# Silu gating, hid_lo on GpSimd and constant lags in the expert loop of a small vision transformer layer

**Trace summary.** How to read it: one execution, slowest core, us unless ns; L and a number is a source line. 1 busy time by engine, 2 the same in 40 slices (tenths; PEclk the granted TensorE clock), 3 DMA queues, 4 the chain that set the end, 5 groups by cost and what they waited for, 6 DMA issues and landing times.

```text
span 128.9 us, 2792 instructions
## 1 busy us (share of the span) xinstructions
PE 116.3 (90%) x955; PEld 107.7 (84%) x955; DVE 109.2 (85%) x268; ACT 70.9 (55%) x164; POOL 90.9 (70%) x93
## 2 busy tenths in 40 slices
PE   6978989998999999999798997899999989999740
PEld 2557979998899998899798996799999979999640
DVE  5999598979967487799889799989998999697971
ACT  4495537837566667776465555346645454456510
POOL 7799956992999767955087979945778987765100
PEclk9999999999999999999999999999999999999995
DMA  3999900016164443000000000000000000000012
GB/s 86 358 405 328 392 33 5 0 30 196 19 188 136 112 117 112 0 5 0 0 3 0 8 0 0 0 0 5 0 0 0 5 0 5 0 0 0 0 61 80
DMA packets 4159, 8.66 MB, mean 67 GB/s; under 512 B 442, under 2 KB 1418, under 8 KB 4146
## 3 DMA queue, kind: packets, MB, share of 16 engines
q1 hardware_dynamic: 4146, 8.50, 20.5%
HBM read 8.04 MB, written 0.45 MB: 66 GB/s over the span
## 4 chain that ended last, share of the span: by engine, by line
PE 59%; DVE 20%; issue 7%; POOL 5%; DMA 3%; ACT 2%; DVEq 1%; SPq 1%; POOLq 0%
PE bank L1148 17%; PE bank L1191 11%; PE bank L1010 7%; DVE hid_lo L873 5%; PE bank L1063 4%; PE bank L975 4%; PE bank L1047 4%; DVE hid L864 3%; DMA we_raw<-w_emb 3%; PE bank L1088 3%; PE bank L1074 2%; PE bank L1171 2%; POOL we_sb L356 2%; POOL we_sb L358 1%; POOL probs L402 1%
## 5 line engine op out<-in xcount | busy, mean ns | idle before, releaser
L419 POOL TENSOR_TENSOR sig_w<-sig,spread 128x256 f32<-128x256 f32 (+1 forms) x24 | 22.9, 954 | 16.0 <-DVE hid L864 6.6
L575 ACT ACTIVATE sig<-gate 128x256 f32<-128x256 f32 (+1 forms) x24 | 10.8, 451 | 21.5 <-DVE gate L841 21.5
L390 POOL TENSOR_TENSOR experts_lo<-stage,experts_hi 128x704 fp32r<-128x704 f32 x12 | 20.2, 1688 | 1.6 <-ACT experts_hi L496 1.6
L426 POOL TENSOR_TENSOR glu<-sig_w,gate 128x256 f32<-128x256 f32 (+1 forms) x22 | 19.7, 895 | 1.7
L1191 PE MATMUL bank<-experts_hi,hid_hi 128*128 128x192 f32 (+1 forms) x60 | 16.6, 277 | 2.7 <-DVE hid_lo L873 2.7
L873 DVE TENSOR_TENSOR hid_lo<-hid,hid_hi 128x256 fp32r<-128x256 f32 (+1 forms) x24 | 17.3, 732 | 0.1
L1191 PE MATMUL bank<-experts_hi,hid_lo 128*128 128x192 f32 (+1 forms) x60 | 16.2, 270 | 0.0
L1191 PE MATMUL bank<-experts_lo,hid_hi 128*128 128x192 f32 (+1 forms) x60 | 16.2, 270 | 0.0
L1148 PE MATMUL bank<-h_ahi,experts_hi 128*128 128x256 f32 (+1 forms) x48 | 15.0, 313 | 0.0
L841 DVE TENSOR_SCALAR gate<-bank,sm 128x256 f32<-128x256 f32 (+1 forms) x24 | 12.4, 518 | 3.0 <-PE bank L1148 2.9
L566 ACT ACTIVATE hid_hi<-hid 128x256 fp32r<-128x256 f32 (+1 forms) x24 | 10.7, 451 | 7.0 <-DVE hid L864 6.5
(11 more groups left out here) (165 smaller groups left out, 347.7 us busy)
## 6 DMA issues: line engine op xcount, KB each, us to landing
stage<-w_experts SPq DMA_DIRECT2D x12, 352.0 KB, 3.2
x_raw<-x_t SPq DMA_DIRECT2D x6, 296.0 KB, 4.9
we_raw<-w_emb SPq DMA_DIRECT2D x1, 480.0 KB, 4.1
wqk_raw<-w_qk SPq DMA_DIRECT2D x1, 384.0 KB, 6.1
out<-result SPq DMA_DIRECT2D x2, 192.0 KB, 2.0
sm<-small SPq DMA_DIRECT2D x1, 271.5 KB, 6.3
sel_raw<-sel SPq DMA_DIRECT2D x1, 240.0 KB
wv_raw<-w_v SPq DMA_DIRECT2D x1, 192.0 KB, 6.7
```

What stands on the lines that cost most here:

```text
L390: pool.tensor_tensor(experts_lo[:, lot, cols], stage[:, k % STAGES, :], experts_hi[:, lot, cols].bitcast(F32), ALU.subtract).then_inc(spli ...
L419: pool.tensor_tensor(sig_w[:, r, 0:n], sig[:, r, 0:n], spread[:, r, 0:n], ALU.mult)\
L426: pool.tensor_tensor(glu[:, r, 0:n], sig_w[:, r, 0:n], gate[:, u % GU_RING, 0:n], ALU.mult)\
L575: act.activation(sig[:, u % RING, 0:n], gate[:, u % GU_RING, 0:n], ACT.Sigmoid, scale=ALPHA)\
```

**Timings so far.**

- time, median of three runs: 130.41 us (130.33 to 131.38)
- profiled execution: 130.72 us
- its span: 128.9 us
- PE busy: 116.3 us (90%)
- DVE busy: 109.2 us (85%)
- POOL busy: 90.9 us (70%)
- ACT busy: 70.9 us (55%)

**Task.**

```python
logits = jnp.einsum('bsh,he->bse', hidden_states, Wr) + br
topk_vals, topk_idx = jax.lax.top_k(logits, TOP_K)          # TOP_K = 2
router_scores = jax.nn.softmax(topk_vals, axis=-1)
gu = jnp.einsum('bsh,ehf->bsef', hidden_states, Wgu) + bgu
gu = jnp.minimum(gu, LIMIT)                                 # LIMIT = 7.0
gate = gu[..., :I]
up = jnp.maximum(gu[..., I:], -LIMIT)
glu = gate * jax.nn.sigmoid(gate * ALPHA)                   # ALPHA = 1.702
activated = (up + 1.0) * glu
down = jnp.einsum('bsei,eih->bseh', activated, Wd) + bd
sel = jnp.take_along_axis(down, topk_idx[..., None], axis=2)
output = jnp.sum(sel * router_scores[..., None], axis=2)
```

**Patch.** ScalarE computes `silu = (ALPHA gate) * sigmoid(ALPHA gate)` in place of the sigmoid, and the spread shares are scaled by 1/ALPHA, so that GpSimd does one product for each unit instead of two. GpSimd does hid_lo for 22 units, VectorE for the last two. The softmax of two scores is written with tanh. The lags no longer change in the loop but for its last units; spread lags by three units, down by six to the end. The rings have seven places and lie outside of the attention's scope. The first route and the transposes of the second part's h1 come at unit 2 instead of 1.

```diff
-            GU_RING, RING = 5, 5
+        GU_RING, RING = 7, 7
...
-        SPREAD = (2, 2, (8, 16))
-        HIDDEN = (4, 4, (8, 13, 18))
-        LO = (5, 5, (9, 14, 19))
-        DOWN = (6, 6, (10, 15, 20))
+        SPREAD = (3, 3, (22, 23))
+        HIDDEN = (4, 4, (23, 24))
+        LO = (4, 4, (23, 24))
+        DOWN = (6, 6, ())
...
-        GLU_ON_DVE = 2
+        LO_ON_DVE = 2
...
@@ gpsimd
-            for u, (part, t) in enumerate(units):
-                n = part_range(part)[1]
+            def weighted(u):
+                n = part_range(units[u][0])[1]
                 r = u % RING
-                pool.wait_ge(sig_done, u + 1)
+                pool.wait_ge(silu_done, u + 1)
                 pool.wait_ge(spread_done, u + 1)
                 if u >= RING:
-                    pool.wait_ge(glu_done, u - RING + 1)
-                pool.tensor_tensor(sig_w[:, r, 0:n], sig[:, r, 0:n], spread[:, r, 0:n], ALU.mult)\
-                    .then_inc(sigw_done, 1)
-                if u >= UNITS - GLU_ON_DVE:
-                    continue
-                pool.wait_ge(sigw_done, u + 1)
+                    pool.wait_ge(hid_done, u - RING + 1)
+                pool.tensor_tensor(glu[:, r, 0:n], silu[:, r, 0:n], spread[:, r, 0:n], ALU.mult)\
+                    .then_inc(glu_done, 1)
+
+            def hidden_lo(u):
+                n = part_range(units[u][0])[1]
+                r = u % RING
+                pool.wait_ge(hid_hi_done, u + 1)
                 if u >= RING:
-                    pool.wait_ge(hid_done, u - RING + 1)
-                pool.tensor_tensor(glu[:, r, 0:n], sig_w[:, r, 0:n], gate[:, u % GU_RING, 0:n], ALU.mult)\
-                    .then_inc(glu_done, 1)
+                    pool.wait_ge(down_ps, tiles_down(u - RING))
+                pool.tensor_tensor(hid_lo[:, r, 0:n], hid[:, r, 0:n], hid_hi[:, r, 0:n].bitcast(F32),
+                                   ALU.subtract).then_inc(hid_lo_done, 1)
+
+            for u in range(LAST_STEP):
+                for v in due(u, SPREAD):
+                    weighted(v)
+                for v in due(u, LO):
+                    if v < UNITS - LO_ON_DVE:
+                        hidden_lo(v)
@@ scalar
-                for k, sign in ((0, 1.0), (1, -1.0)):
-                    act.activation(share[:, k, a:b], gap[:, a:b], ACT.Sigmoid, scale=sign).then_inc(share_done, 1)
+                act.activation(half_gap[:, a:b], gap[:, a:b], ACT.Tanh, scale=0.5).then_inc(half_gap_done, 1)
+                act.wait_ge(half_gap_done, part + 1)
+                for k, sign in ((0, 0.5), (1, -0.5)):
+                    act.activation(share[:, k, a:b], half_gap[:, a:b], ACT.Copy, bias=0.5, scale=sign)\
+                        .then_inc(share_done, 1)
...
-                    act.activation(sig[:, u % RING, 0:n], gate[:, u % GU_RING, 0:n], ACT.Sigmoid, scale=ALPHA)\
-                        .then_inc(sig_done, 1)
-                if u == 1:
+                    act.activation(silu[:, u % RING, 0:n], gate[:, u % GU_RING, 0:n], ACT.Silu, scale=ALPHA)\
+                        .then_inc(silu_done, 1)
+                if u == 2:
                     route_rounded(0)
...
-                    act.activation(spread[:, v % RING, 0:n], bank[spread_bank(v)][:, 0:n], ACT.Copy)\
+                    act.activation(spread[:, v % RING, 0:n], bank[spread_bank(v)][:, 0:n], ACT.Copy,
+                                   scale=1.0 / ALPHA)\
                         .then_inc(spread_done, 1)
@@ vector
-                if u >= UNITS - GLU_ON_DVE:
-                    dve.wait_ge(sigw_done, u + 1)
-                    dve.wait_ge(hid_done, u - RING + 1)
-                    dve.tensor_tensor(glu[:, r, 0:n], sig_w[:, r, 0:n], gate[:, u % GU_RING, 0:n], ALU.mult)\
-                        .then_inc(glu_done, 1)
...
-                if u == 1:
+                if u == 2:
                     route_rests(0)
...
                 for v in due(u, LO):
-                    hidden_lo(v)
+                    if v >= UNITS - LO_ON_DVE:
+                        hidden_lo(v)
@@ tensor
-                pe.wait_ge(hid_lo_done, u + 1)
+                if u < UNITS - LO_ON_DVE:
+                    pe.wait_ge(hid_lo_done, u + 1)
+                else:
+                    pe.wait_ge(hid_lo_last, u - (UNITS - LO_ON_DVE) + 1)
...
-                if u == 1:
+                if u == 2:
                     turn_h1(1)
                     routes(0)
```

More of the change, by code:

```diff
@@ L119, in build_program @@
         gap = sb(ctx, "gap", [P, TILES])
+        half_gap = sb(ctx, "half_gap", [P, TILES])
         share = sb(ctx, "share", [P, 2, TILES])
@@ L169, in build_program @@
             prob_inv = sb(att, "prob_inv", [PAIR_TOKENS, 2, HEADS])
-            NMAX = part_range(1)[1]
-            GU_RING, RING = 5, 5
-            gate = sb(att, "gate", [P, GU_RING, NMAX])
-            up = sb(att, "up", [P, GU_RING, NMAX])
-        sig = sb(ctx, "sig", [P, RING, NMAX])
+        NMAX = part_range(1)[1]
+        GU_RING, RING = 7, 7
+        gate = sb(ctx, "gate", [P, GU_RING, NMAX])
+        up = sb(ctx, "up", [P, GU_RING, NMAX])
+        silu = sb(ctx, "silu", [P, RING, NMAX])
         spread = sb(ctx, "spread", [P, RING, NMAX])
-        sig_w = sb(ctx, "sig_w", [P, RING, NMAX])
         glu = sb(ctx, "glu", [P, RING, NMAX])
@@ L222, in build_program @@
         spread_ps, gate_ps, up_ps = sem("spread_ps"), sem("gate_ps"), sem("up_ps")
-        spread_done, gate_done, up_done, sig_done = (
-            sem(n) for n in ("spread_done", "gate_done", "up_done", "sig_done"))
-        sigw_done, glu_done, hid_done = sem("sigw_done"), sem("glu_done"), sem("hid_done")
+        spread_done, gate_done, up_done, silu_done = (
+            sem(n) for n in ("spread_done", "gate_done", "up_done", "silu_done"))
+        glu_done, hid_done, hid_lo_last = sem("glu_done"), sem("hid_done"), sem("hid_lo_last")
+        half_gap_done = sem("half_gap_done")
         hid_hi_done, hid_lo_done, down_ps = sem("hid_hi_done"), sem("hid_lo_done"), sem("down_ps")
@@ L573, in _ @@
                     if u >= RING:
-                        act.wait_ge(sigw_done, u - RING + 1)
-                    act.activation(sig[:, u % RING, 0:n], gate[:, u % GU_RING, 0:n], ACT.Sigmoid, scale=ALPHA)\
-                        .then_inc(sig_done, 1)
-                if u == 1:
+                        act.wait_ge(glu_done, u - RING + 1)
+                    act.activation(silu[:, u % RING, 0:n], gate[:, u % GU_RING, 0:n], ACT.Silu, scale=ALPHA)\
+                        .then_inc(silu_done, 1)
+                if u == 2:
                     route_rounded(0)
@@ L584, in _ @@
                     if v >= RING:
-                        act.wait_ge(sigw_done, v - RING + 1)
-                    act.activation(spread[:, v % RING, 0:n], bank[spread_bank(v)][:, 0:n], ACT.Copy)\
+                        act.wait_ge(glu_done, v - RING + 1)
+                    act.activation(spread[:, v % RING, 0:n], bank[spread_bank(v)][:, 0:n], ACT.Copy,
+                                   scale=1.0 / ALPHA)\
                         .then_inc(spread_done, 1)
@@ L839, in gates @@
                 if u >= GU_RING:
-                    dve.wait_ge(glu_done, u - GU_RING + 1)
+                    dve.wait_ge(silu_done, u - GU_RING + 1)
                 dve.tensor_scalar(gate[:, r, 0:n], bank[GATE_BANK[u % 2]][:, 0:n],
@@ L873, in hidden_lo @@
                 dve.tensor_tensor(hid_lo[:, r, 0:n], hid[:, r, 0:n], hid_hi[:, r, 0:n].bitcast(F32),
-                                  ALU.subtract).then_inc(hid_lo_done, 1)
+                                  ALU.subtract).then_inc(hid_lo_last, 1)
             def sum_h1(i):
```

**Outcome.** The kernel now needs 1.5% less time.

The changed kernel takes 128.55 us (128.33 to 128.86), the one before 130.56 us with its profiled execution counted in; the ratio is 0.985, 95% interval [0.983, 0.988]. The profiled execution took 128.37 us with a span of 126.6 us.

What follows compares the result with a forecast made beforehand. TensorE was taken to set the expert loop's pace, fed by a chain through VectorE, ScalarE and GpSimd. 130.4 us less 3.8 us of loop waits plus 1.8 us at the end gave 128.4 us, range 126.2 to 131.0.

Steps and rivals of the forecast that it cites:

- 3.8 us to be won from TensorE's waits in the expert loop: Expert loop: 2.7 us of TensorE's waits inside it and 1.1 us concealed by matmul records were to be won.
- 1.8 us to be lost behind the last gate_up: End: about 10 us behind the last gate_up, against 5.5 + 2.7 us, was to cost 1.8 us.
- VectorE loses 22 of its 24 hid_lo: Expert loop: VectorE sheds these, 0.8 us each in the second part; TensorE's 2.7 us of waits on hid_lo can be won.
- GpSimd's count stays nearly the same: Second part: one weighting (1.05 us) plus a similar-length subtraction per unit, about 2.1 us of the 2.6 us TensorE needs.
- 0.7 us on the first route, which a unit's delay should hide: Expert loop: TensorE's 0.7 us wait on the first route should be hidden by delaying it one unit.
- about 10 us behind the last gate_up: End: GpSimd's three weightings and three subtractions, some 6 us, end near 7.3 us; three downs follow, ending there.
- the difference of three, which the sum used: End: three downs left before, six or seven after; three moved behind the last gate_up, which comes 2.7 us earlier.
- The feared case of 132 us: GpSimd at 1.2 us an operation: end grows 1.5 us more, half the loop's waits return; slower by over 1% given 0.16.

**Why the sum was right and its cause wrong.**

The time was forecast at 128.4 us and came to 128.55 us, and both terms of the sum were near: 3.8 us to be won from TensorE's waits in the expert loop, where the loop became 3.6 us shorter, and 1.8 us to be lost behind the last gate_up, where 1.6 us were lost. (From the first part's logits to the second part's first gate_up, TensorE's time fell from 28.96 to 25.82 us, and from there to the end of the last gate_up from 32.67 to 29.50 us; 0.65 and 2.08 us of these are downs that the new lags put elsewhere. The end, from the last gate_up to the first tile of the last down, grew from 5.51 to 9.87 us, of which 2.73 us are three more downs in it.) The remaining 0.4 us of the difference between the two profiled executions lies ahead of the expert loop.

The cause given for the first term was wrong, and that its size came out is luck. The main cause of the measured gain is Silu: with Silu gating alone, the kernel before took 128.87 us, ratio 0.986 [0.980, 0.991], against 0.985 for the whole change. Added in this order, Silu won 1.3 us of the loop's 3.6 us, the lags with the rings and the later route 2.0 us, and the moved subtractions 0.3 us; in the end Silu won 0.7 us, the lags lost 1.9 us and the moved subtractions 0.4 us.

- "VectorE loses 22 of its 24 hid_lo", and so TensorE's waits on them go. This step failed. With all hid_lo put back on VectorE and the rest of the change kept, the kernel took 128.32 us, no more than the changed one, and its loop only 0.3 us more (25.97 and 29.61 us against 25.82 and 29.50 us). With Silu and hid_lo on GpSimd but the old lags, rings and route, it took 131.78 us, more than the kernel before.
- "GpSimd's count stays nearly the same", taken as a queue with room (2.1 of 2.6 us for each unit) beside a separate VectorE. This is where the cause was missed: the two engines are not separate, and the sum has no term for it. In the kernel before, a hid_lo that met a GpSimd instruction was recorded at 1.21 us, one that met none at 0.50 us, and all of it counted as VectorE's busy time. Silu takes 22 of GpSimd's 46 products away. With it alone, the means of the first part fell from 574 to 462 ns for hid and from 666 to 580 ns for hid_lo, and TensorE's waits for hid_lo from 2.7 to 1.2 us (one of 0.7 us in the first part and two, 0.7 us together, in the end went). That VectorE's time shrank by being held less is measured; how much of TensorE's gain this gives apart from the shorter chain (one product of 0.8 to 1.0 us less between sigmoid and hid) was not separated.
- In the end, Silu alone gained 0.7 us (5.51 to 4.79 us). The kernel before did the last two units' second product on VectorE, 0.5 us each, on the chain that the last downs waited for; with Silu neither is done, and TensorE no longer waits for hid_lo there (0.7 us before).
- The lags. They were taken for a part of the gain, and they are a trade. Put on top of Silu, together with the rings and the later route, they win 2.0 us in the loop (27.76 to 25.97 us in its first part, less 0.65 us of downs, and 32.59 to 29.61 us in its second, less 2.08 us) and lose 1.9 us in the end (4.79 to 9.43 us, less 2.73 us): 128.87 us against 128.32 us, with ranges that overlap (128.29 to 129.37 and 128.13 to 128.50 us). What they win are mostly the two waits for hid_lo that Silu alone left in the loop: 0.8 us in the first part and 0.5 us in the second, for a hid_lo recorded at 1.21 us. Put alone on the kernel before they lost time, 132.2 us or more in each execution.
- Moving hid_lo to GpSimd on top of both: 128.32 against 128.55 us, so nothing was gained. With Silu and the long lags TensorE no longer waited for hid_lo in the loop, wherever it was done: with hid_lo on VectorE its one wait for it, 0.9 us, lies in the end.
- "0.7 us on the first route, which a unit's delay should hide." This failed. The delayed route left a wait of 0.8 us for VectorE's gate in its place, since VectorE was busy with the norms and the choice of experts; with the route alone put back the time was 128.43 us.
- The end, "about 10 us behind the last gate_up", held by GpSimd's six instructions: measured 9.87 us, with waits of 1.0 and 0.8 us for GpSimd's hid_lo. The downs left before were four, not three, and seven remain; the difference of three, which the sum used, was right. That GpSimd's queue is the only holder is not so: with the last five hid_lo on VectorE the end took 10.18 us, behind VectorE's own hid_lo and a table load of 1.28 us on ScalarE.
- The feared case of 132 us, in which GpSimd's hid_lo gives the waits back, came about with Silu, hid_lo on GpSimd and the old lags (131.78 us, 3.7 us of TensorE's waits for GpSimd's hid_lo), and not in the changed one. The long lags are what keeps it away.

What stays open: how the lags, the rings and the later route would do apart under Silu alone, though in the changed kernel rings of five (128.61 us) and the earlier route (128.43 us) made no difference; and what hid_lo on GpSimd would do in the kernel before without Silu. A kernel with Silu, long lags in the loop and short ones at its end wasn't tried.

**What to carry to other kernels.**

Ask of each instruction on VectorE with two inputs in SBUF what GpSimd does in the same microsecond: time in which it is held counts as busy, so a full VectorE can be relieved by taking work from GpSimd. A change of several parts that gains can owe all of it to one; here the new lags cost time on the kernel before, and so did the moved subtraction beside Silu with the old lags. The longer distances between stages won 2.0 us in the loop and lost 1.9 us when the pipeline drained, so both belong in the sum.

**What the hardware showed.**

In the kernel before, a VectorE instruction with two SBUF inputs took 0.50 us for 336 columns when no GpSimd instruction ran at its start, and 1.2 us when it began while one of 1.07 us ran; one that reads PSUM took 0.56 us throughout. With Silu and tanh, ScalarE loaded five tables instead of four, 1.28 us each: one more between the first tanh and the first Silu, and none for the second part's tanh between Silu instructions. With the new lags alone on the kernel before, TensorE's granted clock in the profiled execution stood at 1.00 (2.4 GHz) from 110 to 118 us; a wait of 2.2 us for hid_lo ended at 119.13 us, and the clock was 0.50, which is 1.2 GHz, from 120 to 126 us.
